# A fused layer kernel whose x1, x2 and source are turned in 32x32 blocks by VectorE and by DMA

**Trace summary.** How to read it: one execution, slowest core, us unless ns; L and a number is a source line. 1 busy time by engine, 2 the same in 40 slices (tenths; PEclk the granted TensorE clock), 3 DMA queues, 4 the chain that set the end, 5 groups by cost and what they waited for, 6 DMA issues and landing times.

```text
span 914.1 us, 16036 instructions
## 1 busy us (share of the span) xinstructions
PE 897.2 (98%) x5358; PEld 793.0 (87%) x5358; DVE 681.0 (75%) x1699; ACT 537.2 (59%) x961; POOL 263.3 (29%) x253
## 2 busy tenths in 40 slices
PE   6999999999999999999999999999999999999997
PEld 4898898989988888989888898888989889898896
DVE  6878877879997685876857677586776867768576
ACT  4665656566547466574755748457484664847634
POOL 3235231221330224143141432404224042340421
PEclk9999999999999999999999999999999999999999
DMA  8211121121111101101011011101101011010001
GB/s 285 73 71 69 47 72 66 46 92 47 70 70 47 47 24 47 47 23 69 23 46 46 23 49 43 46 26 43 46 23 69 23 46 46 23 69 23 24 24 47
DMA packets 16158, 48.38 MB, mean 53 GB/s; under 512 B 1664, under 2 KB 5120, under 8 KB 16128
## 3 DMA queue, kind: packets, MB, share of 16 engines
q1 hardware_dynamic: 15712, 47.20, 14.7%
q10 hardware_dynamic: 416, 0.80, 0.2%
HBM read 31.21 MB, written 16.78 MB: 53 GB/s over the span
## 4 chain that ended last, share of the span: by engine, by line
PE 95%; DVE 3%; DMA 1%; ACT 1%; issue 0%; POOLq 0%; POOL 0%; ACTq 0%; DVEq 0%
PE pH L1050 34%; PE pO L1191 13%; PE pO L1230 13%; PE pH L1210 12%; PE pO L1196 7%; PE pT L1042 6%; PE pO L1089 3%; PE pO L1050 3%; PE pT L1114 2%; PE pH L1114 2%; DVE kf L682 1%; DMA qkv_raw<-qkv_w_dram 1%; DVE uT_l L969 0%; PE pO L1130 0%; DVE fq L787 0%
## 5 line engine op out<-in xcount | busy, mean ns | idle before, releaser
L262 POOL TENSOR_TENSOR rstd<-veps,half 128x4 f32<-128x4 f32 x62 | 68.1, 1098 | 575.9 <-DVE veps L255 575.9
L888 DVE TENSOR_TENSOR hT_l<-pH,hT_h 128x512 fp32r<-128x512 f32 x128 | 88.3, 690 | 68.0 <-ACT hT_h L573 67.6
L1191 PE MATMUL pO<-w_hl,hT_h 128*128 128x512 f32 x512 | 134.7, 395 | 0.0
L568 ACT ACTIVATE pH<-pH,b1c 128x512 f32<-128x512 f32 x128 | 84.7, 662 | 59.6 <-PE pH L1050 52.0
L1191 PEld LDWEIGHTS pO<-w_hl,hT_h 128*128 128x128 f32 x512 | 92.1, 189 | 15.9
L459 ACT ACTIVATE x<-r,nmr,rstd 128x256 f32<-128x256 f32 x60 | 31.2, 592 | 121.0 <-POOL nmr L264 121.0
L606 ACT ACTIVATE u_sb<-pH,cols 128x512 f32<-128x512 f32 x128 | 86.9, 689 | 24.2 <-PE pH L1210 24.2
L969 DVE TENSOR_TENSOR uT_l<-u_sb,uT_h 128x512 fp32r<-128x512 f32 x128 | 88.5, 692 | 5.9 <-ACT uT_h L610 1.7
L1050 PE MATMUL pH<-x1T_h,w_h 128*128 128x512 f32 x256 | 80.6, 396 | 0.0
L573 ACT ACTIVATE hT_h<-pH 128x512 fp32r<-128x512 f32 x128 | 77.1, 602 | 3.5
L1050 PE MATMUL pH<-x1T_l,w_h 128*128 128x512 f32 x256 | 79.1, 390 | 0.0
(11 more groups left out here) (150 smaller groups left out, 1908.6 us busy)
## 6 DMA issues: line engine op xcount, KB each, us to landing
src_sb<-src_dram SPq DMA_DIRECT2D x16, 512.0 KB, 3.3
x_dram<-x_sb SPq DMA_DIRECT2D x16, 512.0 KB, 2.6
x_in<-x_dram SPq DMA_DIRECT2D x16, 512.0 KB, 3.3
r_sb<-src_dram SPq DMA_DIRECT2D x16, 512.0 KB, 3.4
out_dram<-o_sb SPq DMA_DIRECT2D x15, 512.0 KB, 2.7
w_raw<-w_dram SPq DMA_DIRECT2D x2, 1024.0 KB, 8.7
f_raw<-fw_dram SPq DMA_DIRECT2D x2, 1024.0 KB, 8.0
qkv_raw<-qkv_w_dram ACTq DMA_DIRECT2D x1, 768.0 KB, 6.3
```

Source lines behind the costliest of these rows:

```text
L262: nc.gpsimd.tensor_tensor(rstd[n][:], veps[n][:], half4[:], ALU.pow).then_inc(scale_done[n], 1)
L568: nc.scalar.activation(pH[:, m % 4], pH[:, m % 4], ACT.Gelu, bias=b1c[:, m:m + 1]).then_inc(g_done, 1)
L888: nc.vector.tensor_tensor(hT[1][:, m], pH[:, m % 4], hT[0][:, m].bitcast(F32), ALU.subtract).then_inc(hl_done, 1)
L1191: return nc.tensor.matmul(pO[:, t % 2], hT[0][:, m, t * P:(t + 1) * P], w2_hl[:, m], start=m == 0, stop=m == M - 1)
```

**Starting point.**

| | before |
|---|---|
| time, median of 3 runs (lowest, highest) | 916.14 us (914.99, 916.27) |
| time of the profiled execution | 916.12 us |
| its span | 914.1 us |
| busy: PE, PEld | 897.2 us (98%), 793.0 us (87%) |
| busy: DVE, ACT, POOL | 681.0 us (75%), 537.2 us (59%), 263.3 us (29%) |
| chain that ended last, by engine | PE 95%, DVE 3%, DMA 1%, ACT 1% |
| chain, line 1042 (transposes) | 6% |
| granted TensorE clock | 0.997 of full speed |
| store of 512 KB (x_sb to DRAM), issue to landing | 2.6 us |
| load of 512 KB (source from DRAM), issue to landing | 3.3 us |
| DMA packets | 16158, 48.38 MB, mean 53 GB/s |

**Reference program.**

```python
def _L0_attn_ref(src, ...):          # an inner residual block
    qkv = _layer_norm(src, g1, be1) @ qkv_w + qkv_b          # 16 heads of 16
    qf, kf = elu(q) + 1, elu(k) + 1
    kv = einsum('bhnd,bhne->bhde', kf, v); z = sum(kf, axis=2)
    y = (qf @ kv) / maximum(qf . z, 1e-6)
    x = src + (y @ out_w + out_b)
    return x + gelu(_layer_norm(x, g2, be2) @ w1 + b1) @ w2 + b2      # 256 -> 1024 -> 256

def _L0_ffn_ref(x, W1, b1, W2, b2):  # weights quantised to -1, 0, 1
    return relu(x @ Wq1.T + b1) @ Wq2.T + b2

x = _layernorm(src + _L0_attn_ref(src, ...))
x = _layernorm(x + _L0_ffn_ref(x, ...))
```

**Modification.** VectorE transposes a sample's 128x1024 values in 32x32 blocks in one instruction. One DMA stores them, and four DMAs, one for each group of 32 partitions, load them back with the quadrants exchanged, in rows of 128 values. The split then reads them in SBUF instead of pT, in another order of tokens. This is done for xhat of samples 3 to 15, x1 of samples 2 to 15 and x2 of samples 1 to 14; their sets of transposes on TensorE go, and the high part of x2 is written by VectorE and no longer by ScalarE. The sets of y stay. The two tiles for xhat lie in w1_raw, which is free by then; the new semaphores are left out below.

```diff
 HC = P // HD
+Q = 32
 VW = P + 2
...
     x_dram = nc.dram_tensor("x_dram", (S * P, T * D), F32, kind="Internal").ap()
+    xhat_blocks, x1_blocks, x2_blocks = (nc.dram_tensor(f"{name}_blocks", (P, T * D), F32, kind="Internal").ap()
+                                         for name in ("xhat", "x1", "x2"))
...
             w1_raw = sb(ph, "w1_raw", [P, C, F])
+            src_blocks = w1_raw[:, 0]
+            src_turned = w1_raw[:, 1].rearrange("p (t d) -> p t d", t=T)
             w2_raw = sb(ph, "w2_raw", [P, M, D])
...
             x2_rstd = sb(ph, "x2_rstd", [P, T])
+            blocks = sb(ph, "blocks", [P, T * D])
+            x2_turned = sb(ph, "x2_turned", [P, T, D])
...
+        def blocks_of(source, result):
+            return nc.vector.transpose(result.rearrange("p (b t r) -> p t b r", b=D // Q, t=T),
+                                       source[:].rearrange("p t (b s) -> p t b s", s=Q))
+        def turned_quadrant(turned, dram, j):
+            return (turned[j * Q:(j + 1) * Q].rearrange("p a b -> p (a b)").rearrange("p (c q n) -> p c q n", c=C,
+                                                                                    q=P // Q),
+                    dram.rearrange("(q s) (c j n) -> j s c q n", s=Q, c=C, j=P // Q)[j])
+        def by_token(turned, c):
+            return turned[:].rearrange("p a b -> p (a b)")[:, c * N:(c + 1) * N].rearrange(
+                "p (q t r) -> p t q r", t=T, r=Q)
+        def in_order(part):
+            return part.rearrange("p (t q r) -> p t q r", t=T, r=Q)
...
+                turns = exists(i, DIRECT - 1) and (not isinstance(i, int) or i < S - 1)
+                if turns:
+                    sp.wait_ge(blocks0_done, i + 2 - DIRECT)
+                    sp.dma_start(xhat_blocks, src_blocks).then_inc(s_blocks0, 16)
                 if more:
                     sp.dma_start(src_sb[:, slot], rows_of(src_rows, i + 2)).then_inc(s_src[slot], 16)
+                if turns:
+                    sp.wait_ge(s_blocks0, 16 * (i + 2 - DIRECT))
+                    for j in range(P // Q):
+                        sp.dma_start(*turned_quadrant(src_turned, xhat_blocks, j)).then_inc(s_turned0, 16)
...
+            def turn_x2(i):
+                sp.wait_ge(blocks2_done, i)
+                sp.dma_start(x2_blocks, blocks[:]).then_inc(s_blocks2, 16)
+                sp.wait_ge(s_blocks2, 16 * i)
+                for j in range(P // Q):
+                    sp.dma_start(*turned_quadrant(x2_turned, x2_blocks, j)).then_inc(s_turned2, 16)
             def mlp_step(i, ahead):
+                if exists(i, 1) and (ahead or i == S - 2):
+                    turn_x2(i)
                 if ahead:
+                    sp.wait_ge(blocks1_done, i + 1)
+                    sp.dma_start(x1_blocks, blocks[:]).then_inc(s_blocks1, 16)
                 if exists(i, 1):
+                    sp.wait_ge(s_blocks1, 16 * (i + 1))
+                    for j in range(P // Q):
+                        sp.dma_start(*turned_quadrant(x1, x1_blocks, j)).then_inc(s_turned1, 16)
                     load_residual(i + 2)
...
             def norm_src(j, slot):
-                if exists(j, 1):
+                if exists(j, DIRECT + 1):
+                    act.wait_ge(blocks0_done, j - DIRECT)
+                elif exists(j, 1):
                     act.wait_ge(xTp, 2 * j)
+            def split_src(j):
+                act.wait_ge(s_turned0, 64 * (j + 1 - DIRECT))
+                for c in range(C):
+                    nc.scalar.activation(in_order(xT[0][:, c]), by_token(src_turned, c), ACT.Copy).then_inc(xh_done, 1)
...
                 q_part(i)
-                split(i + 1, xTp, xh_done, xT)
+                if exists(i, DIRECT - 1):
+                    split_src(i + 1)
+                else:
+                    split(i + 1, xTp, xh_done, xT)
...
+            def split_x1(j):
+                act.wait_ge(s_turned1, 64 * (j - 1))
+                for c in range(C):
+                    nc.scalar.activation(in_order(x1T[0][:, c]), by_token(x1, c), ACT.Copy).then_inc(x1h_done, 1)
-                act.wait_ge(x1Tp, 2 * j)
+                if isinstance(j, int) and j <= 2:
+                    act.wait_ge(x1Tp, 2 * j)
+                else:
+                    act.wait_ge(x1l_done, 2 * j)
                 act.wait_ge(s_x, 16 * (j + 1))
...
                             normalise(LN_R, 0, r2, x2)
-                split(i, x2Tp, x2h_done, x2T)
+                if not exists(i, 1):
+                    split(0, x2Tp, x2h_done, x2T)
+                elif not front:
+                    split(1, x2Tp, x2h_done, x2T)
                 if front:
...
                 if ahead:
-                    split(i + 2, x1Tp, x1h_done, x1T)
+                    split_x1(i + 2)
                 if ahead:
-                    act.wait_ge(x2Tp, 2 * (i + 1))
+                    if exists(i, 1):
+                        act.wait_ge(blocks2_done, i)
+                    else:
+                        act.wait_ge(x2Tp, 2)
                     act.wait_ge(x2b_done, i + 1)
...
+            def src_blocks_of(j):
+                dve.wait_ge(xhat_done, T * (j + 1))
+                if exists(j, DIRECT + 1):
+                    dve.wait_ge(s_blocks0, 16 * (j - DIRECT))
+                blocks_of(xhat, src_blocks).then_inc(blocks0_done, 1)
+            def low_src(j):
+                for c in range(C):
+                    dve.wait_ge(xh_done, 2 * j + c + 1)
+                    nc.vector.tensor_tensor(in_order(xT[1][:, c]), by_token(src_turned, c),
+                                            in_order(xT[0][:, c].bitcast(F32)), ALU.subtract).then_inc(xl_done, 1)
                 n, j = (LN_X, 0) if isinstance(i, int) and i == S - 2 else (LN_SRC, i + 2)
+                if exists(i, DIRECT - 1) and ahead:
+                    src_blocks_of(i + 1)
                 k_tile(i, 0)
...
                     moments_level(3, dve, n, j)
-                    split(i + 1, xh_done, xl_done, xT)
+                    if exists(i, DIRECT - 1):
+                        low_src(i + 1)
+                    else:
+                        split(i + 1, xh_done, xl_done, xT)
                 else:
...
+            def x1_blocks_of(j):
+                dve.wait_ge(x1_done, T * (j + 1))
+                if exists(j, 3):
+                    dve.wait_ge(s_blocks2, 16 * (j - 2))
+                blocks_of(x1, blocks[:]).then_inc(blocks1_done, 1)
+            def x2_blocks_of(j):
+                dve.wait_ge(x2_done, T * (j + 1))
+                dve.wait_ge(s_blocks1, 16 * j)
+                blocks_of(x2, blocks[:]).then_inc(blocks2_done, 1)
+            def low_x1(j):
+                for c in range(C):
+                    dve.wait_ge(x1h_done, 2 * j + c + 1)
+                    nc.vector.tensor_tensor(in_order(x1T[1][:, c]), by_token(x1, c),
+                                            in_order(x1T[0][:, c].bitcast(F32)), ALU.subtract).then_inc(x1l_done, 1)
+            def split_x2(j):
+                dve.wait_ge(s_turned2, 64 * j)
+                for c in range(C):
+                    nc.vector.tensor_copy(in_order(x2T[0][:, c]), by_token(x2_turned, c)).then_inc(x2h_done, 1)
+                for c in range(C):
+                    dve.wait_ge(x2h_done, 2 * j + c + 1)
+                    nc.vector.tensor_tensor(in_order(x2T[1][:, c]), by_token(x2_turned, c),
+                                            in_order(x2T[0][:, c].bitcast(F32)), ALU.subtract).then_inc(x2l_done, 1)
...
                         stats(LN_R, j, r2, (0, 1))
-                        if ahead:
-                            split(j + 1, x1h_done, x1l_done, x1T)
+                        if not exists(j, 1):
+                            split(1, x1h_done, x1l_done, x1T)
                     if t >= 2:
                 aggregate(LN_R, j)
+                if ahead and exists(j, 1):
+                    low_x1(j + 1)
...
                         gelu_low(i + 1, m)
-                    split(i, x2h_done, x2l_done, x2T)
+                    if exists(i, 1):
+                        split_x2(i)
+                    else:
+                        split(0, x2h_done, x2l_done, x2T)
                     for m in range(HEAD - 1, M):
...
                         mlp_tile(i + 1, 0)
+                        if ahead:
+                            x1_blocks_of(i + 2)
                     dve.wait_ge(u_done, M * i + m + 1)
...
                 ffn_output(i, 0)
-                if not ahead:
+                if ahead:
+                    x2_blocks_of(i + 1)
+                else:
                     split(S - 1, x2h_done, x2l_done, x2T)
...
                     transposes(x1, x1Tp)
-                else:
+                elif not exists(i, DIRECT - 1):
                     pe.wait_ge(xhat_done, T * (i + 1) + T)
...
                             pe.wait_ge(x1l_done, 2)
-                        else:
+                        elif not exists(i, DIRECT - 1):
```

(21 more changed lines are left out.)

**Effect.** New time over old: 0.9891, so faster.

| | before | after |
|---|---|---|
| time, median (lowest, highest), 4 runs each on one chip | 916.2 us (914.99, 917.01) | 906.12 us (905.55, 906.69) |
| ratio after to before | | 0.9891, 95% interval 0.9874 to 0.9908 |
| span of the profiled execution | 914.1 us | 904.6 us |
| first product of an MLP's second half (end of the first phase) | 300.0 us | 309.8 us |
| from there to the end | 614.1 us | 594.8 us |

The account below looks back on a forecast made before the run. TensorE was taken to bound the kernel: 916 us, minus 22 us kept in the second phase, plus 2 us lost in the first phase's last steps, gives 896 us. The range was 882 to 914 us, faster with 0.85.

Parts of the forecast that it names:

- 41 sets of eight transposes, 0.87 us each, all on the path: TensorE's chain, both phases: removing the sets saves 35.7 us, 24.4 in the second phase and 11.3 in the first.
- A turn takes 1.1 to 1.4 us: On VectorE: transposing 128x1024 values was estimated at 1.1 to 1.4 us, from four statistics of 128x256 taking 1.39 us together.
- The second phase keeps 22 of 24 us: Second phase: VectorE has room, the x2 loads return in time, and only a late second r tile costs some tenths.
- In the first phase 0.8 us of stall eats 0.87 us saved: First phase, each step: the turn ahead of the first k tile stalls TensorE's third KV tile about 0.8 us.
- The last steps lose 2 us: Last first-phase steps: VectorE, busy 14.4 of 16.4 us, has nothing left after 1.3 us more; 2 us lost.
- the strongest way to the other side: Both phases: turns twice the estimate and loads 3 us later stall steps 2 and 1.7 us, 930 us; slower had 0.10.

**Why the prediction missed the size.**

The change made the kernel 10.1 us faster, and 20 us were forecast. The direction and the range held; the gain was half of the forecast. The main cause is the first phase, which was forecast to become 2 us longer and became 9.8 us longer: the turn of the source stands ahead of VectorE's first k tile, TensorE waited 1.15 to 1.37 us for that tile in twelve steps (15.2 us), and so lost more than the 0.87 us a step that the removed transposes gave. With TensorE transposing the source again the kernel took 896.8 us instead of 906.1.

- *41 sets of eight transposes, 0.87 us each, all on the path.* This held where nothing took their place late: TensorE is busy 199.6 of 200 us in the second phase, and a step, which lost two sets, is 1.40 us shorter.
- *A turn takes 1.1 to 1.4 us.* It takes 1.24 us. The Trainium skill, "VectorE: DVE Perf Modes", section "The three transpose paths", says that VectorE transposes 32x32 blocks only and not a whole 128x128. No run here tried anything but the blocks. Since the change turns blocks, it needs the trip through DRAM: a store of 2.6 us and four loads that land 2.8 to 3.1 us after their issue, medians of this trace.
- *The second phase keeps 22 of 24 us.* It kept 19.3. The loss was expected at the second r tile, where TensorE waited 0.2 us in the whole run. It came at the FFN's first product instead: VectorE now makes the high part of x2 as well, ends the low part at 558.1 us, and TensorE starts at 558.4; 32 matmuls take 7.56 us for 7.25. That reading rests on the two traces alone; no run moved this split.
- *In the first phase 0.8 us of stall eats 0.87 us saved.* This is the step that failed. The place and the mechanism were right, the size was not: 1.27 us of wait on average, and a step of 17.1 us where it was 16.5. Two things were left out. The estimate counted the turn alone and took xhat, the normalised source, as ready when VectorE came to it; before the change it was, at 101.28 us in the step read. But the turn had its own wait of 0.4 to 0.5 us for xhat, since the power operation of GpSimd, from which xhat is made, took 1.93 us where it took 1.02. With a comparison of the same length and plain access patterns, one operand of it in PSUM, in place of the low part of xhat, the power took 1.02 us, TensorE's wait was 0.73 us a step, near the forecast's 0.8, and the kernel took 899.9 us; 5.0 us of the gain remain when a clock dip that the profiled execution lacked is set aside. And a gap costs more than its length: the twenty-four matmuls around one of 1.27 us took 1.55 us longer than without it, so that is 0.28 us more a step. With the turn moved behind the second k tile the kernel took 898.3 us, 7.8 less than with the turn in front; with both edits 894.6 us.
- *The last steps lose 2 us.* Too little for the change as made: the three steps that also make the ternary weights went from 16.4 to 17.4 us each, 3.0 us in all. That VectorE has no room in them agrees with the rows: even with both edits they take 16.6 us, with VectorE busy 47.7 of 50 us. The end of the phase was left out of the forecast and lost another 1.8 us. The last turned source came late, after a store of 7.65 us, and the clock dipped while TensorE made the state; no run took these two apart.

Of the strongest way to the other side, nearly nothing came about: the turn was not twice the estimate, and the loads did not hold up the second phase. Only that last store of the first phase was late.

The slow power agrees with a rule of the Trainium skill, "SBUF — State Buffer", section "Who interferes with whom": a VectorE instruction with two SBUF inputs contends with a GpSimd instruction that reads SBUF. In this case's rows the power ends 0.88 us after VectorE's two operations do (99.87 against 98.99 us), as if it did most of its 1.02 us once they are over. With one operand in PSUM it takes 1.02 us, and so it does where it starts 0.20 to 0.64 us ahead of VectorE's operations. The rows don't settle how long the power is held: in the second phase, behind two operations of the same shape for x1, it takes 1.41 us.

**What to carry to other kernels.**

Work taken off the engine that bounds a kernel is worth its length only if what replaces it doesn't stand ahead of something that this engine waits for: look at the first operation behind the new one in the same queue, and at when the new one's input is really ready. Moving an operand from PSUM to SBUF can slow a third engine even where the operation itself keeps its length, so the chain that feeds the new work has to be timed again. A change made of several like parts should be timed part by part: here two of three turns gave 18.7 us, and the third took about 9 of them back.

**What the runs showed of the hardware.**

- GpSimd's power of 128x4 values takes 1.02 us beside a VectorE operation with one PSUM operand. When it starts 0.14 to 0.24 us behind the first of two operations of 128x512 with two SBUF operands each, it takes 1.93 to 2.00 us in the first phase (once 1.33 us, with the turn moved) and 1.41 us in the second. When it starts 0.20 to 0.64 us ahead of them, it takes 1.02 us. Why the second phase loses less stays open. VectorE's operations are equally long in all cases (1.28 and 1.29 us for two).
- A gap of 1.27 us in the middle of TensorE's twenty-four matmuls of 128x512 lengthens them by 1.55 us (7.13 against 5.58 us).
- A transpose of 128x1024 float32 values in 32x32 blocks takes 1.24 us on VectorE, less than four statistics over as many values (1.39 us).
- DMA traffic of 91 MB instead of 48 MB, in four times as many packets, hardly touched the second phase: TensorE is busy 538.2 of 540 us between 320 and 860 us, against 539.6 us before. In the first phase one store of 512 KB, issued right behind two loads of 512 KB, took 7.65 us instead of 2.6.
